# State-space scan with an interleaved projection: other order and banks for B, C, z and G, six weight buffers, background casts in pieces

**Profile.** How to read it: one execution, slowest core, us unless ns; L and a number is a source line. 1 busy time by engine, 2 the same in 40 slices (tenths; PEclk the granted TensorE clock), 3 DMA queues, 4 the chain that set the end, 5 groups by cost and what they waited for, 6 DMA issues and landing times.

```text
span 4322.0 us, 72483 instructions; the slowest of 8 cores (4285.9 to 4322.0 us)
## 1 busy us (share of the span) xinstructions
PE 3535.7 (82%) x21546; PEld 1526.6 (35%) x21546; DVE 2399.3 (56%) x3777; ACT 2263.6 (52%) x2978; POOL 298.2 (7%) x389
## 2 busy tenths in 40 slices
PE   3277888888888885778797988889889989999996
PEld 2233444444444442323232333333333333333332
DVE  4577585575665845656665555363464455535534
ACT  3255474474554721113253646667567767777761
POOL 0001010010110100011010001000000000000000
PEclk6588999999999998989898999999999999999997
DMA  5476233334332214544545454543444544544344
GB/s 144 149 245 177 87 99 109 95 98 100 100 111 87 69 48 152 181 155 138 175 138 181 131 183 118 181 130 132 173 149 152 183 135 155 182 162 179 131 143 151
DMA packets 210062, 606.10 MB, mean 140 GB/s; under 512 B 31328, under 2 KB 55008, under 8 KB 194656
## 3 DMA queue, kind: packets, MB, share of 16 engines
q1 hardware_dynamic: 167408, 441.67, 30.8%
q0 software_dynamic: 23856, 84.31, 6.7%
q10 hardware_dynamic: 18432, 75.51, 5.6%
HBM read 514.24 MB, written 119.01 MB: 147 GB/s over the span
## 4 chain that ended last, share of the span: by engine, by line
PE 43%; DVE 8%; issue 5%; ACT 3%; DMA 3%; DVEq 0%; ACTq 0%; SPq 0%; POOL 0%; POOLq 0%
PE pA L1604 6%; PE pT L1516 6%; PE pT L1529 5%; PE pT L1533 5%; PE pB L1610 5%; PE pEF L1578 4%; PE pT L1539 3%; PE pT L1546 3%; PE pCD L1578 3%; PE pT L1523 2%; ACT pt L1703 1%; DVE tr L1769 1%; DVE xrF L1819 1%; DVE t L1784 1%; DVE den L1871 1%
## 5 line engine op out<-in xcount | busy, mean ns | idle before, releaser
L1703 ACT ACTIVATE pt<-pEF,ebias 128x1024 bf16<-128x1024 f32 x576 | 615.5, 1069 | 746.3 <-PE pEF L1578 466.1
L1703 ACT ACTIVATE pt<-pCD,ebias 128x1024 bf16<-128x1024 f32 (+1 forms) x576 | 585.1, 1016 | 0.0
L1604 PE MATMUL pA<-pt,vb 128*64 128x512 bf16 (+3 forms) x2304 | 444.5, 384 | 3.6 <-ACT pt L1703 1.2
L1610 PE MATMUL pB<-pt,ones 128*64 128x512 bf16 (+3 forms) x2304 | 428.5, 373 | 0.0
L745 PE MATMUL pA<-xnb,winm 128*128 128x512 bf16 x1152 | 316.6, 424 | 128.6 <-DMA winm<-winb_h 55.4
L1027 DVE SCALAR_TENSOR_TENSOR acc<-xs,convw_sb,acc 128x512 f32<-128x512 bf16 x384 | 327.2, 852 | 60.1 <-ACT acc L940 31.5
L1516 PE MATMUL pT<-xn,wsm 128*128 128x512 bf16 x1024 | 279.7, 416 | 69.7 <-DVE t L1784 57.4
L1529 PE MATMUL pT<-xkF,wsm 128*128 128x512 bf16 x1024 | 252.9, 393 | 51.1 <-DVE xrF L1819 49.0
L956 ACT ACTIVATE M<-pCD 128x1024 bf16<-128x1024 f32 x128 | 131.1, 1024 | 257.7 <-PE pCD L802 257.2
L745 PE MATMUL pB<-xnb,winm 128*128 128x512 bf16 x1024 | 243.9, 381 | 17.5 <-ACT sz L989 17.5
L1533 PE MATMUL pT<-wbg,xrF 128*128 128x512 bf16 x1024 | 247.9, 382 | 12.4 <-ACT th L1666 11.7
(11 more groups left out here) (185 smaller groups left out, 5645.1 us busy)
## 6 DMA issues: line engine op xcount, KB each, us to landing
winm<-winb_h SPq DMA_DIRECT2D x238, 256.0 KB, 2.7
xa<-x SPq DMA_DIRECT2D x96, 512.0 KB, 5.3
xb<-x SPq DMA_DIRECT2D x96, 512.0 KB, 8.1
wsm<-wkb_h SPq DMA_DIRECT2D x128, 256.0 KB, 3.2
wbg<-wrb_h SPq DMA_DIRECT2D x32, 1024.0 KB, 7.5
wbg<-wfb_h SPq DMA_DIRECT2D x32, 1024.0 KB, 5.7
x<-xb POOLq DMA_DIRECT2D x64, 512.0 KB, 3.0
wsm<-wqkb_h SPq DMA_DIRECT2D x128, 256.0 KB, 3.3
```

The lines of the kernel that those rows point to most:

```text
L1604: e.matmul(c.pb["A"][64 * half:64 * half + 64, off:512], c.vb[:, slot + kt * 128 + 64 * half:slot + kt * 128 + 64 * half + 64], c.pt[:, pt ...
L1610: ins = e.matmul(c.pb["B"][64 * half:64 * half + 64, off:512], c.ones64, c.pt[:, pt + half * 512:pt + half * 512 + 512 - off], start=(kt = ...
L1703: c.f.exp.up(e.activation(out, banks, AF.Exp, bias=c.ebias[:, 1:2], scale=0.125))
```

**Starting point.**

| | before |
|---|---|
| time, median of 3 runs | 4324.12 us |
| the profiled execution's own time | 4323.99 us |
| its span on the slowest core (core 7) | 4322.0 us |
| spans of the 8 cores | 4285.9 to 4322.0 us |
| TensorE busy | 3535.7 us, 82% of the span |
| VectorE, ScalarE, GpSimd busy | 2399.3, 2263.6, 298.2 us |
| projection matmuls into bank A (first and last start) | 1152, 220.6 to 1503.8 us |
| mean of one into bank A, into bank B | 424, 381 ns |
| GpSimd's state multiplication `tmpS`, mean of one | 1117 ns |
| TensorE busy in 540 to 648 us, in 648 to 756 us | 94.36, 88.91 us of 108 |
| granted TensorE clock in the same two stretches | 0.98, 0.92 of full speed |

**Reference program.**

```python
def layer(x):                                  # x: 8 x 4096 x 1024, fp32
    zxbcdt = layernorm(x) @ in_proj_w          # 1024 -> 4384: z 2048, x 2048, B 128, C 128, dt 32
    z, xBC, dt = split(zxbcdt)
    xBC = silu(causal_conv4(xBC) + conv_b)     # 4 taps along the sequence
    xs, B, C = split(xBC)
    dt = softplus(dt + dt_bias)
    state = exp(A * dt) * state + (xs * dt) (x) B      # scan over the 4096 positions
    y = state . C + xs * D
    g = y * silu(z)
    x = x + (g * rsqrt(mean(g**2) + eps) * norm_w) @ out_proj_w
    x = x + rwkv_ffn(layernorm(x))
    x = x + causal_attention(layernorm(x))     # 16 heads, rope
    x = x + rwkv_ffn(layernorm(x))
```

**Patch.**

- In a block's first round the order of the projection is B, z, x (was B, x, z), in its second C, x, z as before.
- C goes to bank B, the bank of z, and waits for z's eviction of the round before; z of the second round waits for C's eviction; x of the second round does not wait for C.
- The matmuls of G (C against B) go to bank B in round 5 (were in bank F in round 4), after z's eviction of that round; `inter`, which uses bank F, loses its wait for G.
- `winm` has six buffers (was four).
- SyncE issues the weight loads of the next block's first two rounds right after the load of `xnb`, ahead of the block's stores.
- GpSimd issues 56 casts, one in every second round from round 8 (were 6 casts).

```diff
-    c.winm = al("winm", [128, 4 * DM], BF16)
+    c.winm = al("winm", [128, 6 * DM], BF16)
...
         if c2 == 0:
-            seq.append(("B", m, 32))
-        if c2 == 1:
-            seq.append(("C", m, 33))
-        seq.append(("x", n, 16 + c2))
-        seq.append(("z", n, c2))
+            seq += [("B", m, 32), ("z", n, c2), ("x", n, 16 + c2)]
+        elif c2 == 1:
+            seq += [("C", m, 33), ("x", n, 16 + c2), ("z", n, c2)]
+        else:
+            seq += [("x", n, 16 + c2), ("z", n, c2)]
...
+NW = 6
...
-        e.wait_ge(c.a.ip.sem, i - 3)
-        e.dma_start(winm(c, i), c.winb_h[IP_SEQ[i][2]]).then_inc(s["aw%d" % (i % 4)], 16)
+        e.wait_ge(c.a.ip.sem, i - NW + 1)
+        e.dma_start(winm(c, i), c.winb_h[IP_SEQ[i][2]]).then_inc(s["aw%d" % (i % NW)], 16)
...
-            if n < NB:
+            if n < NB and (m < 0 or c2 >= 2):
                 sp_a_weights(c, e, n)
...
         if m + 2 < NMEGA:
             sp_a_xn(c, e, m + 2)
+            sp_a_weights(c, e, 16 * (m + 2))
+            sp_a_weights(c, e, 16 * (m + 2) + 1)
         if m >= 0:
             for tt in range(4):
                 sp_a_store(c, e, m, tt)
...
-    later = {8: ("wffn", c.wkb_h, c.wk_l), 24: ("wffn", c.wrb_h, c.wr_l), 40: ("wffn", c.wfb_h, c.wf_l),
-             56: ("wqkv", c.wpb_h, c.wproj_l), 72: ("wqkv", c.wqkb_h, c.wqk_l),
-             88: ("wqkv", c.wvb_h, c.wv_l)}
+    later = [("wffn", c.wkb_h[j], c.wk_l[j]) for j in range(8)]
+    for sem, dst, src in (("wffn", c.wrb_h, c.wr_l), ("wffn", c.wfb_h, c.wf_l), ("wqkv", c.wpb_h, c.wproj_l),
+                          ("wqkv", c.wvb_h, c.wv_l)):
+        later += [(sem, dst[h][:, k:k + DM], src[h][:, k:k + DM]) for h in range(2) for k in range(0, 4096, DM)]
+    later += [("wqkv", c.wqkb_h[j], c.wqk_l[j]) for j in range(16)]
...
-        if i in later:
-            sem, dst, src = later[i]
+        if i >= 8 and i % 2 == 0 and (i - 8) // 2 < len(later):
+            sem, dst, src = later[(i - 8) // 2]
             e.dma_start(dst, src).then_inc(s[sem], 16)
...
     if kind == "z":
         bank = c.pb["B"]
         if n >= 1:
             e.wait_ge(c.a.z.sem, n)
+        if n % 16 == 1:
+            e.wait_ge(c.a.acc.sem, XEV["C", m])
+        if n % 16 == 6:
+            e.wait_ge(c.a.Gm.sem, m + 1)
+    elif kind == "C":
+        bank = c.pb["B"]
+        e.wait_ge(c.a.z.sem, 16 * m + 1)
     else:
         bank = c.pb["A"]
-        if XEV[kind, n] >= 2:
-            e.wait_ge(c.a.acc.sem, XEV[kind, n] - 1)
+        before = XEV[kind, n] - (2 if kind == "x" and n % 16 == 1 else 1)
+        if before >= 1:
+            e.wait_ge(c.a.acc.sem, before)
...
 def pe_a_G(c, e, m):
-    if m > 0:
-        e.wait_ge(c.a.tY.sem, 16 * m - 6)
+    e.wait_ge(c.a.z.sem, 16 * m + 6)
     for q in range(4):
-        ins = e.matmul(c.pb["F"][:, q * 128:(q + 1) * 128], bc_chunk(c, "B", m, q),
+        ins = e.matmul(c.pb["B"][:, q * 128:(q + 1) * 128], bc_chunk(c, "B", m, q),
                        bc_chunk(c, "C", m, q), start=True, stop=True)
...
-            pe_a_ip(c, e, "x", n)
+            if c2 > 0:
+                pe_a_ip(c, e, "x", n)
         if 0 <= i < NB:
             pe_a_state(c, e, i)
         if n < NB:
             pe_a_ip(c, e, "z", n)
         if 0 <= i < NB:
             pe_a_inter(c, e, i)
+        if n < NB and c2 == 0:
+            pe_a_ip(c, e, "x", n)
...
-        if c2 == 4 and n < NB:
+        if c2 == 5 and n < NB:
             pe_a_G(c, e, n // 16)
```

More of the change, by code:

```diff
@@ L203, in build_core_program @@
                              "as1", "st0", "st1", "wo0", "wo1")
-            + tuple("%s%d" % (n, b) for n in ("xt", "aw", "wf", "wb") for b in range(4)))
+            + tuple("%s%d" % (n, b) for n in ("xt", "wf") for b in range(4))
+            + tuple("%s%d" % (n, b) for n in ("aw", "wb") for b in range(6)))
     with ExitStack() as st:
@@ L536, in signals_a @@
         c.s[n] = nc.alloc_semaphore(n)
-    for b in range(4):
-        for n in ("aw", "wf", "wb"):
+    for n, count in (("aw", NW), ("wf", 4), ("wb", NW)):
+        for b in range(count):
             c.s["%s%d" % (n, b)] = nc.alloc_semaphore("%s%d" % (n, b))
@@ L563 @@
 NG = 34
+NW = 6
 def winm(c, i):
-    return c.winm[:, (i % 4) * DM:(i % 4 + 1) * DM]
+    return c.winm[:, (i % NW) * DM:(i % NW + 1) * DM]
 def wst(c, i):
@@ L594, in turns @@
     m, c2 = n // 16, n % 16
-    kinds = (["B"] if c2 == 0 else ["C"] if c2 == 1 else []) + ["x", "z"]
+    kinds = ["B", "z", "x"] if c2 == 0 else ["C", "x", "z"] if c2 == 1 else ["x", "z"]
     return [IP_TURN[kind, m if kind in "BC" else n] for kind in kinds]
@@ L603, in sp_a_weights0 @@
         e.wait_ge(c.a.wc.sem, i + 1)
-        e.dma_start(c.winb_h[IP_SEQ[i][2]], winm(c, i)).then_inc(s["wb%d" % (i % 4)], 16)
+        e.dma_start(c.winb_h[IP_SEQ[i][2]], winm(c, i)).then_inc(s["wb%d" % (i % NW)], 16)
     if i + 4 < NG:
@@ L615, in sp_a_weights @@
         if i == NG:
-            for b in range(4):
-                e.wait_ge(s["wb%d" % b], 16 * len(range(b, NG, 4)))
-        e.wait_ge(c.a.ip.sem, i - 3)
-        e.dma_start(winm(c, i), c.winb_h[IP_SEQ[i][2]]).then_inc(s["aw%d" % (i % 4)], 16)
+            for b in range(NW):
+                e.wait_ge(s["wb%d" % b], 16 * len(range(b, NG, NW)))
+        e.wait_ge(c.a.ip.sem, i - NW + 1)
+        e.dma_start(winm(c, i), c.winb_h[IP_SEQ[i][2]]).then_inc(s["aw%d" % (i % NW)], 16)
 def sp_a_wout(c, e, j):
@@ L722, in pool_a @@
             colrep(c.tab, (m % 2) * 384 + 256 + q * 32 + hg * 8, 8)))
-    e.wait_ge(s["wffn"], 48)
-    e.wait_ge(s["wqkv"], 48)
+    e.wait_ge(s["wffn"], 16 * 24)
+    e.wait_ge(s["wqkv"], 16 * 32)
 def pe_a_ip(c, e, kind, n):
@@ L734, in pe_a_ip @@
     else:
-        e.wait_ge(s["aw%d" % (i % 4)], 16 * len(range(NG + (i - NG) % 4, i + 1, 4)))
+        e.wait_ge(s["aw%d" % (i % NW)], 16 * len(range(NG + (i - NG) % NW, i + 1, NW)))
     if kind == "z":
@@ L813, in pe_a_inter @@
         e.wait_ge(c.a.tY.sem, i)
[L814 to L817, removed]
     e.wait_ge(c.a.zero.sem, 2)
@@ L928, in act_a_xev @@
     k = XEV[kind, n]
+    bank = c.pb["B" if kind == "C" else "A"][:, 0:512]
     e.wait_ge(c.a.ip.sem, IP_TURN[kind, n] + 1)
@@ L936, in act_a_xev @@
         e.wait_ge(c.a.BTm.sem, n - 1)
-    c.a.xev.up(e.copy(raw[:, 3:515], c.pb["A"][:, 0:512]))
+    c.a.xev.up(e.copy(raw[:, 3:515], bank))
     if k >= 3:
         e.wait_ge(c.a.conv.sem, k - 2)
-    c.a.acc.up(e.activation(c.acc[:, (k % 2) * 512:(k % 2 + 1) * 512], c.pb["A"][:, 0:512],
+    c.a.acc.up(e.activation(c.acc[:, (k % 2) * 512:(k % 2 + 1) * 512], bank,
                             AF.Identity, bias=c.convb_sb[:, cc:cc + 1],
@@ L1036, in dve_a_wc @@
     e.wait_ge(c.s["wf%d" % (i % 4)], 16 * (i // 4 + 1))
-    if i >= 4:
-        e.wait_ge(c.a.ip.sem, i - 3)
-        e.wait_ge(c.s["wb%d" % (i % 4)], 16 * (i // 4))
+    if i >= NW:
+        e.wait_ge(c.a.ip.sem, i - NW + 1)
+        e.wait_ge(c.s["wb%d" % (i % NW)], 16 * (i // NW))
     c.a.wc.up(e.tensor_copy(winm(c, i), wst(c, i)))
@@ L1129, in dve_a @@
                 e.wait_ge(c.a.M.sem, 16 * (k - 1))
-            c.a.Gm.up(e.tensor_copy(c.Gm[:, (k % 2) * 512:(k % 2 + 1) * 512], pb["F"][:, 0:512]))
+            c.a.Gm.up(e.tensor_copy(c.Gm[:, (k % 2) * 512:(k % 2 + 1) * 512], pb["B"][:, 0:512]))
         if c2 == 15 and m >= 0:
```

**Predicted.** TensorE was taken to bound the scan stage, with waits and lower clock at block starts; six starts at 14 us less each gave 84 us, so 4324 - 84 = 4240 us, range 4200 to 4290 us.

**After the run.** The changed kernel took 4203.3 us in its profiled execution, and 4209.46 us in another one, against 4321.8 and 4324.12 us before.

What follows compares the result with a forecast made beforehand.

Steps and rivals of the forecast that it cites:

- no change beyond 2%: Whole kernel: chance 0.51 of a time within 2% of before, against 0.04 for slower by over 2%.
- faster: Whole kernel: chance 0.45 of being faster by over 2%, that is below 4238 us.
- The place: Scan stage: TensorE sets the time, busy 94.36 of 108 us inside a block; the change acts on block starts.
- The size of one start: Block start after an output projection: 20 us of waits and lower clock become 5.5 to 6 us, six times.
- Its parts: One block start: waits of 4.36 us (B's weights), 1.67 and 4.49 us (x), 3.21 us (G), plus lower clock.
- C's wait for z's eviction: Block start: stays in part, 3.5 us in place of 4.49, and 2 us of lower clock after it.
- the longest weight wait: Scan stage: 10.9 us, taken as the unhidden load of `xnb` after the first block, which stays.
- the smaller casts: GpSimd's casts: they even out DMA traffic but are credited nothing.
- A start that was not counted: Scan stage: the gain was counted at six starts, those after an output projection, 14 us each.
- The rival: GpSimd: 56 cast issues each delay a round by over 3 us, 170 us, ending near 4412 us; slower chance 0.04.

**Why the prediction was wrong.**

The forecast was 4240 us, 84 us faster, and "no change beyond 2%" a little likelier than "faster". The changed kernel took 4203 and 4209 us, 118 us and 2.7% less. The main cause of the gain is what the forecast named, the waits of TensorE at the start of a block and the lower clock after them: 14.6 us at each of six starts, 88 us. A second cause, two weight waits that lasted as long as a large cast, was worth 20 us, and the forecast took the longer of them for something else.

- **The place.** TensorE sets the time in the scan stage, and the change acts on block starts. Right: the part behind the stage kept its length (2705.8 us before, 2709.2 after).
- **The size of one start.** The forecast was that 20 us of loss fall by 14, at six starts. Measured, a start's first six rounds fell from 66.8 to 52.1 us, 14.6 us. Right. Six times that is 88 of the 97.8 us gained between the first and the last output projection.
- **Its parts.** The forecast named the loads ahead of the stores, the order and banks of B, C and z, and G's new bank, and by its rows they were to give 6.0, 3.6 and 4.7 us at each start. Measured, the three parts undone one by one, it was 6.2, 4.1 and 3.9 us. With the next block's weight loads issued behind the stores again, and six buffers kept, the changed kernel took 4239.04 and 4247.48 us, 37 us more: the largest part, and one of program order in SyncE's queue, not of buffers. With the old order and bank A for B, C and x it took 4230 to 4242 us, 28 us more. With G back in bank F it took 4236.78 and 4238.78 us; up to the last output projection that is 28 us more. All three were right in kind.
- **C's wait for z's eviction, the one that was to be left at a start.** Forecast 3.5 us and 2 us of lower clock; measured 2.44 us, and 3.45 and 2.05 us for the two groups of eight matmuls behind it, that is 1.7 us more than at 1.89 us each. Right in kind, a little too dear.
- **The step that failed: the longest weight wait.** The forecast took the wait of 10.9 us for a load of the activations `xnb` that nothing hides after the first block, let it stay, and credited the smaller casts nothing. That load goes with a wait of its own, 7.2 us before and 6.0 us after. The 10.9 us stood in a later round, and a second wait of 10.4 us far behind it, and both ended within 0.5 us of the landing of a large cast (21.3 us for 2 MB, 32.5 us for 4 MB). With the six large casts put back, the changed kernel took 4224.08 and 4230.57 us, about 20 us more; with the pieces alone, the kernel before got 21 us faster (4308.18 us in the median of six); and with only those two casts in pieces the changed kernel kept its time (4206.72 and 4208.12 us, and 4241.65 us in an execution in which four cores had a lower clock). So the smaller casts, priced at nothing, were worth 20 us.
- **A start that was not counted.** The forecast had six starts, those behind an output projection. The first two blocks have the same waits without one. Up to the first output projection 20.6 us were gained. With the large casts put back 9.6 us of them were lost again, with the old order 3.4 us, and with G in bank F 4.1 us; the 3.5 us that remain were not separated. So 11 us are not the casts', and at least 7.5 of these are the same waits.
- **The rival,** that each of the 56 cast issues holds GpSimd for several us and the kernel gets slower, did not happen: an issue took 0.54 to 0.57 us, whether it moved 256 KB or 4 MB, and GpSimd had been idle for at least 4.7 us ahead of each one. (Its price added to the forecast, 4240 + 170 us, is 4410 us and not 4412.)

So of the 34 us by which the forecast fell short, 20 are the casts, 11 the first two blocks, and 3 to 4 somewhat better starts.

**What to carry to other kernels.**

A wait's total over a stage says how much, not why: look up where each of the long ones stands and add issue and landing time of every transfer in flight, as a background transfer that ends when the wait ends is the suspect. Before buying buffers, see what stands ahead of the load in its issuing queue, since a load behind a store that waits for results came late here with six buffers as with four. A large background cast is cheap as long as the loads beside it land before they are needed. Here the loads ran three column blocks ahead, about 11 us (an estimate from the 3.6 us that a column block and what goes with it take): beside casts of 13 to 15 us they took at most 10.2 us and nothing waited, beside casts of 21.3 and 32.5 us they took up to 22.0 and 27.8 us. It was enough to cut those two.

**What the runs showed of the hardware.**

- Loads of 256 KB on SyncE's queue, 2.7 us in the median, took up to 22.0 and 27.8 us while a cast of 2 MB or 4 MB from GpSimd's queue was under way, and the one that TensorE waited for was in within 0.5 us of the cast. In the stretch from 361 to 383 us of the kernel before, the cast's queue moved 2.10 MB in 80 packets (26 KB each); the same weight in pieces took 256 packets (8 KB each), and with all casts in pieces the loads in the stage took at most 8.0 us. A cast of 13.1 us moved its 2.10 MB in 80 packets as well, and the loads beside it took at most 9.9 us, so packets of one size went with loads of 9.9 and of 22.0 us. The Trainium skill ("DMA: Bandwidth & Descriptors", section "Queues, rings and completion order") says that an engine takes turns between its queues packet by packet; large packets on one queue fit the long loads, but no run changed the packets alone. The section "Bandwidth" of the same page of the Trainium skill advises to batch transfers to 1 MiB and more for bandwidth. In this kernel the 56 transfers of 256 KB beat the six of 2 to 4 MB by 20 us: the DMA engines were busy for 0.24 to 0.43 of the time in the stretches from 432 to 1512 us of the kernel before, and TensorE waited for when two loads landed.
- The granted clock in 540 to 648 us and 648 to 756 us was 0.98 and 0.92 before, 1.00 and 0.98 after. In the start shown of the kernel before, a wait of 1.67 us on bank A was followed by a group of 3.57 us, and a weight wait of 4.36 us had stood 5 us earlier; with the old order put back into the changed kernel the same wait had no weight wait ahead of it and a group of 1.89 us behind it. Eight matmuls in 3.57 us against 1.89 us are the levels of 1.2 and 2.4 GHz. Over six starts and eight cores the group behind this short wait (1.67 us, in one start 1.95) took 3.29 us or more in 34 of 48 cases before and 1.89 us in all 48 with the old order put back. Removing one wait thus also made the next one cheaper. But a wait does not always bring the lower level: in the changed kernel the group behind C's wait of 2.44 us took 1.89 us at some starts and up to 3.57 us at others.
